# Selective-scan layer: the convolution of one pair of channel blocks moved from TensorE to GpSimd

### What does this kernel compute?

```python
proj = hidden_states @ in_proj_w
x, z = jnp.split(proj, 2, axis=-1)
x = jnp.transpose(x, (0, 2, 1))
z = jnp.transpose(z, (0, 2, 1))
xp = jnp.pad(x, ((0, 0), (0, 0), (K - 1, 0)))        # K = 4
xc = conv_b[None, :, None]
for k in range(K):
    xc = xc + conv_w[None, :, k:k + 1] * xp[:, :, k:k + Lq]
xc = jax.nn.silu(xc)
ssm_p = jnp.einsum('bdl,ed->ble', xc, x_proj_w)
...
dt = jax.nn.softplus(dt + dt_bias[None, :, None])
ys = _selective_scan(xc, dt, A, Bm, Cm)
y = (ys + D_param[None, :, None] * xc) * jax.nn.silu(z)
return jnp.einsum('bdl,hd->blh', y, out_proj_w)
```

### Which lines change?

TensorE no longer convolves the first pair of blocks. GpSimd does: a product of tap 0 into xc, then for taps 1 to 3 a product into x_in, which is free by then, and an addition into xc, seven passes of 128x512 in slots 7, 8, 11 and 12. ScalarE then applies Silu with its bias in place, in slot 14. The copy of the third pair into padded, which takes the place of the first, and the load of the next x_in wait for the last pass.

```diff
-        5: [("dt", 3), ("x", 0), ("y", 0)], 6: [("conv_first", 0)], 7: [("conv", 0), ("out_scale", 0)],
-        8: [("x_first", 1), ("out_apply", 0)], 9: [("dt", 4), ("x", 1), ("y", 1)],
-        10: [("conv_first", 1)], 11: [("conv", 1)], 12: [("x_first", 2)],
-        13: [("dt", 5), ("x", 2), ("y", 2)], 14: [("conv_first", 2)], 15: [("conv", 2)],
+        5: [("dt", 3), ("x", 0), ("y", 0)], 6: [], 7: [("taps", 0), ("out_scale", 0)],
+        8: [("taps", 1), ("x_first", 1), ("out_apply", 0)], 9: [("dt", 4), ("x", 1), ("y", 1)],
+        10: [("conv_first", 1)], 11: [("taps", 2), ("conv", 1)], 12: [("taps", 3), ("x_first", 2)],
+        13: [("dt", 5), ("x", 2), ("y", 2)], 14: [("silu_taps", 0), ("conv_first", 2)], 15: [("conv", 2)],
...
                 wait(sp, front_done, (b - 1) * NF + TC)
+                wait(sp, taps_done, (b - 1) * 7 + 7)
                 sp.sem_inc(pace, 1)
                 load_x(b)
...
+            def taps(t, tap):
+
+                b, parity = t
+                if tap == 0:
+                    first_use(pool, t)
+                    pool.wait_ge(front_read, b * NF + FRONT["x", 0] + 1)
+                    wait(pool, y_ready, (b - 1) * DC)
+                pair = xc[:, parity, 0:2, :]
+                product = pair if tap == 0 else x_in[:, 0, :].rearrange("p (k l) -> p k l", k=2)
+                wait(pool, taps_done, b * 7 + max(0, tap * 2 - 1))
+                pool.sem_inc(pace, 1)
+                X.tensor_tensor(product, padded[:, 0, :, tap:tap + L],
+                                conv_w[:, 0:2, tap:tap + 1].to_broadcast([P, 2, L]), ALU.mult).then_inc(taps_done, 1)
+                if tap > 0:
+                    pool.wait_ge(taps_done, b * 7 + tap * 2)
+                    pool.sem_inc(pace, 1)
+                    X.tensor_tensor(pair, pair, product, ALU.add).then_inc(taps_done, 1)
...
             def x_part(t, i):
 
                 b, parity = t
                 bank_full(b, ("x", i))
+                if i == 2:
+                    act.wait_ge(taps_done, b * 7 + 7)
...
+            def silu_taps(t, n):
+
+                b, parity = t
+                first_use(act, t)
+                act.wait_ge(taps_done, b * 7 + 7)
+                for j in range(2):
+                    A.activation(xc[:, parity, j, :], xc[:, parity, j, :], ACT.Silu, bias=conv_b[:, j:j + 1])
+                A.preload_act_table_set(exp_and_ln)
```

More of the change, by code:

```diff
@@ L868, in selective_scan @@
         dt_done, dt_parts, dt_ready = sem("dt_done"), sem("dt_parts"), sem("dt_ready")
-        dt_split = sem("dt_split")
+        dt_split, taps_done = sem("dt_split"), sem("taps_done")
         decay_ready, input_ready = sem("decay_ready"), sem("input_ready")
@@ L1059, in _ @@
             batches("pool", pool, main, {
-                "norm": norm, "dt": make_dt, "y": gate_y, "out": out})
+                "taps": taps, "norm": norm, "dt": make_dt, "y": gate_y, "out": out})
         @block.scalar
@@ L1178, in _ @@
             batches("act", act, main, {
-                "norm_apply": norm_apply, "out_scale": out_scale, "turn": turn, "x": x_part, "conv": conv_part, "z": z_part, "silu_z": silu_z,
+                "norm_apply": norm_apply, "out_scale": out_scale, "turn": turn, "x": x_part, "conv": conv_part, "silu_taps": silu_taps, "z": z_part, "silu_z": silu_z,
                 "ssm": ssm_square, "ssm_mean": ssm_root, "dt": softplus})
```

### Where does the old version spend its time?

One profiled execution on the slowest core, in us unless ns is written; L12 is line 12 of the kernel. 1 busy time (PEld: TensorE's weight loads), 2 busy tenths in 40 slices (PEclk: granted clock), 3 DMA queues, 4 the chain that ended last, 5 costly groups with the idle time before them and its releaser, 6 DMA issues. The chain is left out here.

```text
span 1872.8 us, 21996 instructions
## 1 busy us (share of the span) xinstructions
PE 1668.4 (89%) x6290; PEld 1112.6 (59%) x6290; DVE 1500.1 (80%) x2277; ACT 977.7 (52%) x2002; POOL 885.7 (47%) x684
## 2 busy tenths in 40 slices
PE   8999999999964779989999999999899999674997
PEld 3454454444432558768767677777687677442743
DVE  4778877878873159999899898998898999994455
ACT  3234343343320368678677676686786776550311
POOL 1111111111111057768777677777677777770111
PEclk9999999999986899999999999999999999997989
DMA  8001000000000220300300301102103003003101
GB/s 305 23 12 34 18 25 28 17 18 29 12 17 17 67 102 1 114 1 1 124 1 1 125 1 71 55 1 91 36 1 124 1 1 114 1 1 124 36 34 57
DMA packets 40013, 86.01 MB, mean 46 GB/s; under 512 B 8337, under 2 KB 9617, under 8 KB 39889
## 3 DMA queue, kind: packets, MB, share of 16 engines
q1 hardware_dynamic: 39888, 84.60, 13.0%
HBM read 71.75 MB, written 12.85 MB: 45 GB/s over the span
## 5 line engine op out<-in xcount | busy, mean ns | idle before, releaser
L1024 POOL TENSOR_TENSOR c_state<-c_dtx,c_B_all 128x1024 f32<-128x1024 f32 x256 | 602.2, 2358 | 125.9 <-PE c_y L1293 124.4
L1198 DVE TENSOR_TENSOR_SCAN c_decay<-c_decay,c_state 128x1024 f32<-128x1024 f32 x256 | 586.4, 2290 | 37.6 <-POOL c_state L1024 14.3
L1293 PE MATMUL c_y<-c_state,c_ident 128*128 128x256 f32 x2048 | 494.7, 386 | 55.1 <-DVE c_state L1200 54.8
L1081 ACT ACTIVATE c_decay<-c_dt,c_A_neg 128x256 f32<-128x256 f32 x1024 | 426.8, 464 | 213.2 <-DVE c_state L1200 210.7
L1293 PEld LDWEIGHTS c_y<-c_state,c_ident 128*128 128x128 f32 x2048 | 388.0, 192 | 146.1 <-DVE c_state L1200 67.9
L1200 DVE TENSOR_TENSOR c_state<-c_decay,c_C_all 128x1024 f32<-128x1024 f32 x256 | 313.4, 1224 | 8.8
L1322 PE MATMUL c_front<-c_xnT,c_in_proj 128*128 128x256 f32 x992 | 240.6, 388 | 6.3 <-ACT c_z L1138 3.6
L1322 PEld LDWEIGHTS c_front<-c_xnT,c_in_proj 128*128 128x128 f32 x992 | 185.3, 191 | 49.5 <-issue 17.3
L681 PE MATMUL a_down_bank<-a_w_down,a_actT 128*128 128x512 f32 x352 | 164.1, 616 | 4.3 <-ACT a_actT L595 4.3
L639 PE MATMUL a_mm<-a_w_gate,a_xnT 128*128 128x512 f32 (+1 forms) x384 | 153.4, 556 | 3.3 <-DMA a_w_gate<-w_gate 1.9
L639 PE MATMUL a_mm<-a_w_up,a_xnT 128*128 128x512 f32 (+1 forms) x384 | 155.1, 554 | 0.0
(11 more groups left out here) (244 smaller groups left out, 1869.4 us busy)
## 6 DMA issues: line engine op xcount, KB each, us to landing
c_B_all<-bc_rows SPq DMA_DIRECT2D x32, 512.0 KB, 7.8
c_C_all<-bc_rows SPq DMA_DIRECT2D x32, 512.0 KB, 8.5
a_x_in<-x SPq DMA_DIRECT2D x16, 256.0 KB, 2.7
c_in_proj<-in_proj SPq DMA_DIRECT2D x2, 2048.0 KB, 15.7
a_x_res<-x SPq DMA_DIRECT2D x16, 256.0 KB, 2.7
x_after_router<-a_x_out SPq DMA_DIRECT2D x16, 256.0 KB, 2.1
c_x_in<-x_after_router SPq DMA_DIRECT2D x8, 512.0 KB, 3.8
c_x_res<-x_after_router SPq DMA_DIRECT2D x8, 512.0 KB, 3.7
```

The lines of the kernel that those rows point to most:

```text
L1024: X.tensor_tensor(state[:, g, :].rearrange("p (n l) -> p n l", n=GN), a, B_all[:, parity, g * GN:(g + 1) * GN, :], ALU.mult).then_inc(inpu ...
L1081: last = A.activation(decay[g % 2][:, n, :], dt[:, j % 2, :], ACT.Exp, scale=A_neg[:, j, g * GN + n:g * GN + n + 1])
L1198: V.tensor_tensor_scan(hidden, hidden, state[:, g, :], 0.0, ALU.mult, ALU.add).then_inc(scanned, 1)
L1293: last = T_.matmul(y_bank[j % 2][:, 0:L], ident[:], state[:, g, n * L:(n + 1) * L], start=(g == 0 and n == 0), stop=(g == G - 1 and n == G ...
```

### How long did it take before?

| what | value |
|---|---|
| median of 3 runs | 1874.33 us (1872.75 to 1877.02) |
| profiled execution | 1874.61 us, span 1872.8 us, granted clock 0.962 |
| busy over the span: TensorE, VectorE, ScalarE, GpSimd | 89%, 80%, 52%, 47% |
| busy of 100 us from 1150 us on | 95.2, 92.4, 70.6, 72.2 us |
| L1233, once per batch: first and last start | 664.1 and 1545.7 us, so a batch takes 125.9 us |
| VectorE's idle time before L1233, ended by ScalarE's c_rms | 20.9 us in 7 times, longest in the stretch looked at 3.3 us |
| VectorE: scan L1198, product L1200, mean of one | 2290 and 1224 ns, 256 each |

### Faster or slower?

The edit hardly moved the run time (+0.47%).

| | before | after |
|---|---|---|
| median of 6 runs each | 1874.05 us | 1883.32 us |
| ratio | | 1.0047, 95% interval 1.0029 to 1.0065 |
| span of the profiled execution | 1872.8 us | 1881.9 us, granted clock 0.961 |
| busy: TensorE, VectorE, ScalarE, GpSimd | 89%, 80%, 52%, 47% | 87%, 80%, 52%, 50% |

The kernel became slower by 9.3 us. The first block has the page's costliest groups after: the input product, the answer to the earlier trace rows, keeps its duration, and the new passes on GpSimd are short (L1057 is the product, L1062 the addition; from the view of GpSimd's groups). The last entries of a line are the engine's idle time before the group.

What follows compares the result with a forecast made beforehand. It took VectorE to set the pace, with TensorE hardly less busy. Late scans cost +16 us, against about 3 us from the first front end and 0 to 7 elsewhere: +11, 1885 us, between 1872 and 1895.

Steps and rivals of the forecast that it cites:

- VectorE sets the pace: Scan stage: scan and product run end to end, scans 3.47 us apart; relieving TensorE helps only where VectorE waits, 0 to 1 us per batch.
- A scan 2.3 us late, seven times, +16 us: Slot 14's moved Silu with table loads, 3.45 us against 1.15 us of slack, delays the next decay and scan in seven batches.
- GpSimd absorbs its passes: Seven passes, together 9 us per batch, nearly all absorbed by three slots of lead; perhaps some tenths late at their end.
- About 3 us from the first batch's front end: Front end of the first batch: TensorE's lighter work saves about 3 us.
- 0 to 7 us given back elsewhere, by TensorE's relief: Outside the first batch's front end: TensorE, relieved of 3.8 us per batch, gains 0 to 7 us where VectorE waits for it.
- The +11 of the forecast: Whole kernel: net loss in us, from +16 against about 3 in the first front end and 0 to 7 elsewhere; 1885 us.
- The strongest counter-case of the prediction: Earlier sums shrink VectorE's 3.3 us wait for B and C each batch, Silu overlaps better: 1866 us; any faster outcome had 0.13.

### Why was the prediction right?

The forecast was 1885 us with a range of 1872 to 1895; measured were 1883.32 against 1874.05 us before, 9.3 us more.

**The main cause is ScalarE's Silu of the first pair, with its two table loads, in a slot where ScalarE already had the work of dt and a copy.** It is ScalarE's slot 14, which falls in the time of VectorE's slot 16, as ScalarE works ahead. The next decay comes late, and VectorE, which sets the pace, waits for it. Moving that Silu alone, with the convolution left on TensorE and nothing new on GpSimd, made VectorE's scan late in the same place (by 2.3 to 2.7 us in each of seven batches) and took the kernel to 1880.18 us (ratio 1.0044, 1.0028 to 1.0061). Joining the Silu to that of the third pair, between the same two loads, with everything else of the change kept, gave 1873.07 us (0.9993, 0.9978 to 1.0008). Adding GpSimd's passes alone gave 1872.38 us (0.9996, 0.9981 to 1.0012). The three ran beside a kernel before of 1872.31 us.

**VectorE sets the pace: right.** It was read from scans that start 3.47 us apart, with product and scan end to end. Leaving out three of the four taps of the first pair on TensorE, 2.8 us per batch, left the stretch from first to last scan at 1017.4 us, against 1017.0.

**A scan 2.3 us late, seven times, +16 us: right.** ScalarE's group was priced at 3.45 us from the same group elsewhere and set against 1.15 us of slack. The scan after slot 16 came 2.58 us late in six batches and 1.7 in the first, 17.2 us together. The part above 2.3 is made of small ones, such as the Silu pair at 0.91 us where it reads SBUF, against 0.84 from PSUM. The Trainium skill, "ScalarE: Activation LUTs", section "What ACT_TABLE_LOAD costs", puts a switch of table sets at 2.66 us, 1283 ns of load and 1380 of drain. The trace agrees on the load, 1.28 us, but shows nothing like the drain around it: copy, load, Silu, load and decay follow each other within 0.02 us. By the Trainium skill's figure two switches would be an estimated 5.3 us; the trace has 2.6 for both loads, and the measurement decides.

**GpSimd absorbs its passes: right.** They came out at 8.0 us per batch, since the products with a broadcast tap took 1.04 us each instead of the 1.25 that was scaled from the larger product; the additions took 1.27. The forecast had GpSimd absorb nearly all and be some tenths late at the end of the passes. In one of the later batches the input product of slot 16 was finished 0.5 us ahead of its scan; in the first batch the scan waited 0.74 us for it, and in the other six it did not wait. That cost nothing by itself: the scan after it, which waits for ScalarE, was less late by about as much (1.7 us in place of 2.6).

**About 3 us from the first batch's front end: right.** No scan runs there and TensorE's convolution is on the chain. From c_shift to the first scan it took 56.5 us instead of 59.2. With one tap instead of four it took 56.6.

**0 to 7 us given back elsewhere, by TensorE's relief: the size holds, the reason does not.** The +11 of the forecast counts about 2 of these 0 to 7. Slots 18, 22 and 24 gave back 6.9 us and other slots took 1.6, 5.3 together, so the sum came out as +17.2 - 2.7 - 5.3 = 9.2 where +16 - 3 - 2 was forecast. What was given back was to come from TensorE having less to do, which brings the sums forward. They do come forward, but only for some slots. This is how long after VectorE's product the sum of that slot ended (median of the seven batches, us, worked out from the timelines; TensorE's ends are modelled):

```
slot                                       9     16    19
before                                    3.1   4.9   5.3
after                                     2.1   4.9   4.5
Silu moved alone                          2.9   4.9   4.5
Silu joined to that of the third pair     2.1   4.9   4.7
first pair with one tap on TensorE        3.1   4.9   5.3
GpSimd's passes alone                     3.1   4.9   5.3
```

By slot 16 nothing is left of the relief in any kernel. In slot 19 the sums come sooner just in those kernels in which a scan came late before, with TensorE relieved or not: while VectorE waits, TensorE works off its backlog. With the relief alone (three of the four taps left out) slots 22 and 24 changed by less than 0.3 us; with the moved Silu alone, TensorE's work untouched, they gave back 5.1 of the 6.0 us. The other 0.9 stays open. Later in the batch the product that gives dt, B and C then starts sooner, 2.8 us ahead of the scan of slot 24 after and with the moved Silu alone, 2.3 before and with the relief alone, and VectorE's wait before it makes c_rbcT, the normed rows of that product, shrinks. These are the rows of that wait, from 700 to 1720 us, before, after, with the moved Silu alone, with the joined Silu, and with the relief alone (total us, times, longest):

```profile
DVE c_rbcT L1233 <- ACT c_rms L1159: 20.9, 7, 3.3
```

```profile
DVE c_rbcT L1263 <- ACT c_rms L1189: 16.9, 7, 2.7
```

```profile
DVE c_rbcT L1243 <- ACT c_rms L1169: 17.8, 7, 3.0
```

```profile
DVE c_rbcT L1264 <- ACT c_rms L1190: 17.7, 7, 2.9
```

```profile
DVE c_rbcT L1233 <- ACT c_rms L1159: 20.9, 7, 3.3
```

In slot 22 a wait of VectorE for ScalarE's decay, 1.4 us in seven batches before, is gone.

The strongest counter-case of the prediction, that this wait would shrink and make the kernel faster (1866 us), was thus half seen: the wait shrank by 4.0 us, by another cause than TensorE's relief, and far less than the 17.2 us that came in.

**Where the relief went.** TensorE lost 3.8 us of work per batch, 26.5 us in seven, and the scans did not speed up. These are TensorE's waits after the change, from 700 to 1720 us; before, the first was 49.1 us in all, the second 17.7, and the third did not occur:

```profile
PE c_y L1323 <- DVE c_state L1230: 77.8, 55, 2.9
PE c_front L1367 <- ACT c_padded L1137: 12.5, 7, 1.8
PE c_front L1352 <- ACT c_xc L1149: 9.7, 7, 1.4
```

Nearly all of the rise of the first, 27.5 us, stands in slots 7 to 9, where the work was taken away: TensorE waits there for VectorE's next product. The wait for the copy of the first pair into padded, 14.6 us in slot 8, fell away with its convolution, and that for the copy of the second pair, in slot 12, rose from 3.1 to 12.5 us. The third wait is no part of the relief: it is for the Silu of the third pair, which ScalarE makes late behind the moved one, and it is there with the Silu moved alone too, at 7.2 us. With one tap of four on TensorE for the first pair the new wait was another, 10.8 us in seven batches, for the Silu of the first pair to free the single front bank.

### What carries over to other kernels?

Look at what a change moves on the engines that it doesn't mean to relieve: here the convolution's way from TensorE to GpSimd gained only 2.7 us, in the first batch's front end, and the activation that had to follow it decided the time. A group of instructions with its own table loads is priced from its first load to the next useful instruction (3.5 us here) and set against the slack of the very slot that receives it, not against the engine's mean busy share (52%). Where such a group must go late, put it beside another of the same table set: that took away the loss here (1873.07 us against 1872.31 before, no difference clear of noise).

### What did the runs show of the hardware?

- A GpSimd product of 128x512 with one operand broadcast along the row took 1.04 us, and an addition of two full operands of that shape 1.27 us. The product with one operand broadcast over the states, 128x1024, stayed at 2.35 us, 2.3 ns per element where the addition has 2.5 and the product with the broadcast along the row 2.0.
- GpSimd's passes ran under VectorE's scans and products without lengthening them: the 35 scans that overlap such a pass have a mean of 2290 ns and the 21 products 1224 ns, as the others and as before. Both VectorE operations read one operand from PSUM here and one from SBUF; with both in SBUF nothing was measured.
- A table load took 1.28 us and stood within 0.02 us of the activations on either side. A pair's Silu between two loads held ScalarE for 3.45 us reading PSUM and 3.5 reading SBUF.
